# Last phase of a fused attention and mixture-of-experts layer: output banks, table order and scatters regrouped

## What was changed

- The output of the second layer (`y_bank`) lay in one bank of PSUM for all 12 early tiles, and in two banks in turn for the 27 late ones. Now it is in one bank for tiles 0 to 4, and in two in turn from tile 5 on; the wait on the bias sum (`f_s`) is then for that of two tiles before, where it was that of the tile before. Tile 5 also waits for the copy of the last group's logits.
- GpSimd: the eight scatters of the groups 6 and 7 are issued in a row. Before, each of group 6 was followed by a memset of a scratch tile (`apart`), and an early output scatter (`put_early(2)`) with another memset stood between the groups.
- VectorE: group 6 has its scores before its positions; group 7 has its positions before its scores. The bias sums and scalings of the early tiles 3 and 4 stand in other places between the steps of the table.
- ScalarE: two weight copies (`take_early`) stand later in its order.

```diff
+    Y_APART = 5
@@
-        def y_bank(s_early, b):
-            return ps[:, 4 if s_early or b % 2 == 0 else 6, 0:D]
+        def y_bank(shares, b):
+            return ps[:, 4 if shares or b % 2 == 0 else 6, 0:D]
+
+        def shares_y(s):
+            return isinstance(s, int) and s < Y_APART
@@ GpSimd
-            for t in range(TG):
-                scatter(NG - 2, [t])
-                apart()
-            put_early(2)
-            apart()
+            scatter(NG - 2)
             scatter(NG - 1)
-            for s in range(3, EARLY):
+            for s in range(2, EARLY):
                 put_early(s)
                 apart()
@@ ScalarE
             build_scale(NG - 2)
-            take_early(6)
             gate_exp(NG - 1)
             keep_in(5, 5)
+            take_early(6)
             gelu(4, 0)
             build_scale(NG - 1)
+            keep_in(6, 6)
             take_early(7)
-            keep_in(6, 6)
             gelu(5, 1)
@@ TensorE
             def outer(s, b, e):
-                early = isinstance(s, int) and s < EARLY
-                if isinstance(s, int) and s <= EARLY:
+                if shares_y(s):
                     if s > 0:
                         pe.wait_ge(f_s, s)
                 else:
                     pe.wait_ge(f_s, s - 1)
+                if isinstance(s, int) and s == Y_APART:
+                    pe.wait_ge(s_lgs, NG)
                 pe.wait_ge(f_g, s + 1)
@@ VectorE
             scale_add(1, 1, 0)
+            score_sum(NG - 2)
+            score_inverse(NG - 2, False)
             position_rows(NG - 2)
             position_own(NG - 2)
             position_sum(NG - 2)
             position_out(NG - 2)
-            score_sum(NG - 2)
-            score_inverse(NG - 2, False)
             add_bias(2, 2)
             route_max(NG - 1)
             route_below(NG - 1)
             route_first(NG - 1)
-            score_sum(NG - 1)
-            score_inverse(NG - 1, False)
             scale_add(2, 2, 0)
-            add_bias(3, 3)
             position_rows(NG - 1)
             position_own(NG - 1)
             position_sum(NG - 1)
             position_out(NG - 1)
-
+            score_sum(NG - 1)
+            score_inverse(NG - 1, False)
+            add_bias(3, 3)
             early_rest()
             v.tensor_tensor(cnt[:, :], ...).then_inc(s_tab, 1)
             v.tensor_scalar(last_row[:, 0:E], ...).then_inc(s_last, 1)
+            scale_add(3, 3, 0)
             dve.wait_ge(s_tab, 1)
             v.tensor_tensor(full[:, :, :], ...).then_inc(s_tab, 1)
+            add_bias(4, 4)
             dve.wait_ge(s_tab, 2)
             v.tensor_reduce(nt[:, :], full[:, :, :], AX.X, ALU.add).then_inc(s_tab, 1)
-            scale_add(3, 3, 0)
-            add_bias(4, 4)
             dve.wait_ge(s_tab, 3)
```

More of the change, by code:

```diff
@@ L981, in outer @@
                     pe.wait_ge(f_s, s - 1)
+                if isinstance(s, int) and s == Y_APART:
+                    pe.wait_ge(s_lgs, NG)
                 pe.wait_ge(f_g, s + 1)
                 for c_ in range(FC):
-                    last = mm(y_bank(early, b), gT[:, b % 2, c_, :], w2_sb[:, bass.ds(e * (FC * D) + c_ * D, D)],
+                    last = mm(y_bank(shares_y(s), b), gT[:, b % 2, c_, :], w2_sb[:, bass.ds(e * (FC * D) + c_ * D, D)],
                               start=(c_ == 0), stop=(c_ == FC - 1))
@@ L1552, in add_bias @@
                 w = w_early[s] if early else w_slot[b]
-                v.tensor_tensor(y1[:, b % 2, :], y_bank(early, b), w[:, F:F + D], ALU.add).then_inc(f_s, 1)
+                v.tensor_tensor(y1[:, b % 2, :], y_bank(shares_y(s), b), w[:, F:F + D], ALU.add).then_inc(f_s, 1)
             def scale_add(s, b, k):
```

## The computation

```python
x = L0_attn_x                                   # (4, 1024, 128) float32
mod = (_silu(L0_c) @ L0_wmod).reshape(4, 6, 1, -1)
sa, ca, ga, sb, cb, gb = (mod[:, i] for i in range(6))
ga, gb = ...                                    # sign(g) * max(|g|, 0.25)
h = _layernorm(x) * (1 + ca) + sa
x = x + ga * _L0_attn_ref(h, ...)               # block-local linear attention, 8 heads, blocks of 32
h = _layernorm(x) * (1 + cb) + sb
x = x + gb * _L0_ffn_ref(h, ...)

def _L0_ffn_ref(hidden_states, w_red, wg, w1, b1, w2, b2):   # E, D, F = 8, 128, 512
    ...
    gates = softmax(x @ w_red @ wg_n.T)
    idx = argmax(gates)                         # one expert of eight for each token
    scores = take_along_axis(gates, idx[:, None], axis=1)
    h = gelu(x @ w1[e] + b1[e])                 # written for all e; only e = idx is kept
    y = h @ w2[e] + b2[e]
    return y[idx] * scores
```

## Baseline

| | |
|---|---|
| time, median of 3 | 274.21 us (273.72 to 274.88) |
| the profiled execution | 273.41 us, span 271.7 us |
| mean granted TensorE clock | 0.992 of full speed |
| busy, share of the span | PE 91%, DVE 82%, ACT 67%, POOL 59% |
| chain that ended last | PE 56%, DVE 13%, issue 7%, POOL 7%, DMA 3% |

### Profiler output for the unedited kernel

One profiled execution on the slowest core, in us unless ns is written; L12 is line 12 of the kernel. 1 busy time (PEld: TensorE's weight loads), 2 busy tenths in 40 slices (PEclk: granted clock), 3 DMA queues, 4 the chain that ended last, 5 costly groups with the idle time before them and its releaser, 6 DMA issues.

```text
span 271.7 us, 11509 instructions
## 1 busy us (share of the span) xinstructions
PE 246.3 (91%) x4004; PEld 182.2 (67%) x4005; DVE 223.6 (82%) x743; ACT 182.3 (67%) x479; POOL 159.2 (59%) x199
## 2 busy tenths in 40 slices
PE   7699889999999999999999887997788999999960
PEld 3354555666766757667666565777678999999950
DVE  6778899999999999999999999687974776667640
ACT  2865657787687777868777655758866766766730
POOL 4423135174188487595771857786889974455550
PEclk9999999999999999999999999999999999999996
DMA  6910001955407218031040044222466444344300
GB/s 174 259 45 2 2 4 43 307 114 155 127 33 209 82 53 250 17 102 62 2 149 16 12 154 128 110 87 80 160 185 182 131 131 132 117 113 124 114 21 0
DMA packets 21583, 28.44 MB, mean 105 GB/s; under 512 B 3343, under 2 KB 16531, under 8 KB 21536
## 3 DMA queue, kind: packets, MB, share of 16 engines
q1 hardware_dynamic: 17920, 19.26, 25.7%
q0 software_dynamic: 3296, 8.41, 8.7%
q10 hardware_dynamic: 320, 0.13, 0.2%
HBM read 15.38 MB, written 10.64 MB: 96 GB/s over the span
## 4 chain that ended last, share of the span: by engine, by line
PE 56%; DVE 13%; issue 7%; POOL 7%; DMA 3%; SPq 1%; ACT 1%; POOLq 1%; DVEq 0%; ACTq 0%
PE ps L883 14%; PE ps L956 9%; PE ps L984 8%; PE ps L847 6%; PE ps L894 6%; DVE phi L1259 5%; PE ps L908 3%; PE ps L923 2%; POOL sorted_rows L504 2%; DMA rin<-sorted_rows 2%; PE ps L916 2%; PE ps L950 2%; PE ps L935 1%; PE ps L836 1%; POOL out L569 1%
## 5 line engine op out<-in xcount | busy, mean ns | idle before, releaser
L639 ACT ACTIVATE ebuf<-ps 128x512 f32<-128x512 f32 x128 | 69.5, 595 | 29.8 <-PE ps L883 29.5
L1259 DVE SCALAR_TENSOR_TENSOR phi<-ebuf,ps 128x512 f32<-128x512 f32 x128 | 81.1, 675 | 2.6 <-ACT ebuf L639 2.5
L883 PE MATMUL ps<-qk,proj_w 64*128 64x512 f32 x384 | 62.0, 427 | 4.9 <-DVE phi L1259 4.3
L701 ACT ACTIVATE gT<-ps,b_cols 128x128 f32<-128x128 f32 x156 | 44.6, 368 | 17.1 <-PE ps L956 13.9
L984 PE MATMUL ps<-w_sb,gT 128*128 x312 | 42.2, 278 | 4.2 <-DVE y L1553 2.8
L984 PEld LDWEIGHTS ps<-w_sb,gT 128*128 128x128 f32 x312 | 37.9, 192 | 6.1 <-issue 5.9
L883 PEld LDWEIGHTS ps<-qk,proj_w 64*128 64x128 f32 x384 | 31.2, 184 | 15.8 <-issue 4.1
L569 POOL DMA_INDIRECT out<-yo,tok x27 | 27.4, 1013 | 21.5 <-DVE yo L1569 19.0
L504 POOL DMA_INDIRECT sorted_rows<-rec,pos x32 | 32.8, 1024 | 8.5 <-issue 7.5
L894 PEld LDWEIGHTS ps<-phi 128*32 128x32 f32 x2048 | 22.5, 112 | 20.4 <-issue 13.5
L894 PE MATMUL ps<-phi 128*32 128x32 f32 x2048 | 29.6, 199 | 0.2 <-ACT a_sb L652 0.2
(11 more groups left out here) (205 smaller groups left out, 421.6 us busy)
## 6 DMA issues: line engine op xcount, KB each, us to landing
rin<-sorted_rows SPq DMA_DIRECT2D x39, 192.5 KB
vbd<-vals SPq DMA_DIRECT2D x32, 68.0 KB
w1b<-in_L_ffn_w SPq DMA_DIRECT2D x4, 512.0 KB
w_sb<-in_L_ffn_w SPq DMA_DIRECT2D x8, 256.0 KB
sorted_rows<-pad_rec SPq DMA_DIRECT2D x9, 192.5 KB, 6.0
x_all<-in_L_attn_x SPq DMA_DIRECT2D x2, 256.0 KB, 3.5
w1b<-in_L_ffn_b SPq DMA_DIRECT2D x1, 512.0 KB
sorted_rows<-rec,pos POOLq DMA_INDIRECT x32, 2.9
```

Source lines behind the costliest of these rows:

```text
L639: nc.scalar.activation(ebuf[:, h % 2, j, :], x_ps[h % 2][:, j, :], ACT.Exp, scale=1.0 / SHRINK, bias=math.log(SHRINK) - 1.0).then_inc(s_ex ...
L701: last = nc.scalar.activation(gT[:, b, c_, :], h_ps[b][:, j, i * P:(i + 1) * P], ACT.Gelu, bias=b1_cols[:, bass.ds(e * FC + c_, 1)])
L883: last = mm(x_ps[h % 2][:, j, :], proj_w[rows, w_part, h, :], qk_of(g, part, h // HT)[rows, :], start=w_part < part, stop=w_part == part)
L1259: last = v.scalar_tensor_tensor(out=phi[:, h % 4, j, :], in0=ebuf[:, h % 2, j, :], scalar=SHRINK, in1=x_ps[h % 2][:, j, :], op0=ALU.min, o ...
```

## Timing with the edit

Faster: a run takes 0.64% less time than it did.

The changed kernel takes 272.65 us, median of 20 executions (271.18 to 273.89), against 274.38 us for the kernel before, timed beside it (20 executions, 272.93 to 277.17). The ratio is 0.9936 with a 95% interval of 0.9914 to 0.9957: 1.7 us, or 0.6%, faster, with an interval of 1.2 to 2.4 us. The forecast was 2.3 us.

A forecast was written before the change was run, and what follows sets the result against it. The prediction took GpSimd's last eight scatters and tile 12's fetch as the bound, then the early tiles; 1.9 + 0.5 + 0.9 - 1.0 = 2.3 us less gave 271.9 us, range 270.0 to 273.8.

The forecast's parts named there:

- In a row they need 8.8 us instead of 12.2, and they start 0.85 us earlier.: GpSimd's last eight scatters: 3.4 us less from first to last, and group 6's scores no longer wait 0.85 us behind its positions.
- Together tile 12 could be fetched 4.2 us earlier.: Fetch of tile 12 behind the last scatter: shorter scatters and their earlier start together bring it 4.2 us forward.
- The early tiles become the limit, with ScalarE at 2.08 us a tile.: ScalarE, tiles 7 to 11: four tiles take 8.3 us instead of 10.19; 1.9 us of the scatters' gain is lost waiting.
- The size of the terms.: Early tiles: 1.9 us from tiles 7 to 11, 0.5 without copies, 0.9 from tiles 5 and 6, minus 1.0 at tile 5.
- With two output banks TensorE no longer waits for bias sums.: TensorE, early tiles: a second bank ends waits for bias sums behind the table's steps, so four tiles take 1.9 us less.
- The way to a slower time, that unbroken scatters hold up VectorE and let TensorE's clock fall.: VectorE's small steps held up, TensorE idle before tile 4's second layer: about 275.8 us; chance of slower 0.05.

## Afterwards

### Why the prediction came out right, and where its steps were off

The forecast was 271.9 us, 2.3 us faster. The kernel became 1.7 us faster (ratio 0.9936, interval 0.9914 to 0.9957), 272.65 us; by the traces, counted from the turn of the first tile on TensorE to its last second layer, 2.17 us. That tile 12 would be fetched earlier, and that the early tiles would then be the limit, was right. That the sum came out so near is partly luck, since its terms were off in both directions.

**The main cause: eight scatters in a row, which let tile 12 be fetched earlier.** Tile 12 is the first tile that needs the last group's records. With only this part of the change the kernel took 0.992 of the time before, which is all of the timed gain, and 1.61 of the 2.17 us in the traces. With only this part left out the ratio was 0.998, not clear of no gain, and 0.78 us in the traces. And with the scatters in a row but tile 12's fetch held where it had been, the ratio was 0.9997: all of it gone.

**Point by point.**

- *"In a row they need 8.8 us instead of 12.2, and they start 0.85 us earlier."* Right. Counted from the first tile's turn, the last scatter started 4.1 us earlier, against 4.2 forecast.
- *"Together tile 12 could be fetched 4.2 us earlier."* Wrong: the fetch was issued 2.4 us earlier. The forecast carried over the 2.93 us that the last scatter took to land before, where it was the last of four in a row; as the last of eight, with the fetch of an early tile issued beside it, it took 4.6 us. It also left out a second path to the fetch: the table of rows, ready at 197.5 us, and six register loads of row numbers on SyncE, which together took until 201.2 us, the very time at which the last scatter landed. The sum did not suffer, since the early tiles came last in it anyway.
- *"The early tiles become the limit, with ScalarE at 2.08 us a tile."* Right in kind. In the changed kernel's chain of waits no DMA is left there; it runs over ScalarE's GELUs and weight copies. With those copies shortened, the GELU of tile 8 came 0.94 us sooner. But the fetch was forecast to be there 1.9 us before the early tiles were through, and it was only about half a microsecond; with the shortened copies the scatter and the fetch were at once the limit again in the trace.
- *The size of the terms.* From tile 7's GELU to tile 11's I forecast 1.9 + 0.5 = 2.4 us less; it was 1.34 less (10.19 to 8.85). ScalarE did not run at 2.08 us a tile throughout: it waited 0.73 us before tile 8's GELU, with register loads in its queue, and later 0.86 us for TensorE's turn of tile 11. Tile 5's GELU came 0.4 us later, not 1.0 (from the turn of tile 0: 22.78 to 23.16), and from tile 5 to 7 the gain was 1.20, not 0.9. The errors partly cancel: 1.34 + 1.20 - 0.38 = 2.16, against 1.9 + 0.5 + 0.9 - 1.0 = 2.3 forecast.
- *"With two output banks TensorE no longer waits for bias sums."* This is the step that named a wrong cause. The waits did go for the tiles from 5 on: the 1.47 us before tile 5's second layer and the 0.71 us before tile 7's. But they went without the second bank as well. With all early tiles in one bank again, the changed kernel had the same ratio, 0.9936, and up to tile 9 each second layer kept its place. The bias sums had become early enough by themselves: VectorE's new order puts them before the table's steps, and VectorE itself got through those steps sooner. The new order was not needed for the timed gain either. With the scatters in a row, tile 12 is turned 35.58 us after tile 0 with both bank and orders new, at 35.76 with the orders alone, at 36.18 with the banks alone, and at 36.15 with neither, where it was 37.54 before. So the orders are worth about 0.4 to 0.6 us, and the second bank nothing that the traces show. The forecast step holds only for the kernel that keeps the memsets and the spacing: there banks and orders together brought the early tiles through 1.5 us sooner, but TensorE then waited 0.97 us for the fetch.
- *The way to a slower time, that unbroken scatters hold up VectorE and let TensorE's clock fall.* The opposite happened. The memsets between the scatters had been holding VectorE: steps of 4 and 8 elements took 0.49 and 0.56 us and ended as the memset ended, against 0.17 us once it was gone. With only the scatters changed, the table was 0.72 us sooner. That it was the memsets is read from ends that agree; no run took out the memsets and kept the spacing. The trace of the kernel before has it: a step on 8 elements that takes three times as long as its neighbours. TensorE waited 1.31 us before tile 4's second layer in the changed kernel, and its clock stayed at the full 2.4 GHz.

**Why one part could bring most of it.** Before the change two things ended together: the fetch of tile 12 landed at 205.18 us, and TensorE finished the first layer of tile 11 at about 205.1. To move the early tiles alone is worth nothing, as the run with the held fetch shows. To move the fetch alone is worth at most 0.4 us, by an estimate from the traces: a turn can start 0.89 us behind the start of the first layer ahead of it, as in the changed kernel, which gives 204.9 us instead of 205.32. The scatters in a row moved both. The early tiles gained from the memsets that VectorE was rid of. The fetch gained 1.7 us: 0.7 because the last scatter no longer landed behind the loads of row numbers, and 1.0 because the table and those loads came sooner. I had missed what VectorE would gain and expected 0.15% from this part alone; it brought 0.8%.

### What to carry to other kernels

Where a stage starts on several conditions, list each with its time before crediting the removal of one: here the last scatter's landing, the table with its register loads, and the tiles ahead all lay within about half a microsecond of each other after the change, so of the 4.2 us forecast for the fetch only 2.4 came. Operations put in to space DMAs have a cost on their neighbours: look for small VectorE steps that end exactly when a GpSimd row ends. And don't carry the landing time of a DMA over to a stretch where more DMAs run beside it.

### What the runs showed of the hardware

- Scatters of 192.5 KB, issued every 1.26 us: the last of four in a row took 2.8 to 2.9 us to land, the last of eight 4.6 to 5.2 us. In the changed kernel an earlier one of the eight took as little as 3.1 us, and the last was issued together with a fetch of 192.5 KB, so the number in a row is not shown to be the reason. The DMA engines were busy 0.58 of the time from 190 to 200 us before, 0.69 after.
- VectorE's CAST and TENSOR_SCALAR steps took 0.56 and 0.49 us instead of 0.17 beside a GpSimd memset and ended with it. Such steps that started 0.2 us or more into GpSimd's issue of an indirect DMA ended with that issue (0.74 and 0.61 us), while steps that started 0.04 and 0.12 us into one took 0.17 us. Nor does a memset hold every step: a CAST of one element, at 188.49 us in the kernel before and beside a memset, took 0.12 us.
- TensorE's clock differs between executions in code that is the same. In 33 to 36 us TensorE was busy 1.52 of 3 us in both kernels; then the changed kernel's profile shows a granted clock of 0.50, the 1.2 GHz level, and the other 1.00. Of the eight profiles four have such a dip, and they turn tile 0 at 169.00 to 170.20 us, the four without at 167.72 to 168.26. That difference is as large as the effect under study, and it lies ahead of the code that was changed.
- Six loads of a row number into SyncE's registers took 3.8 us (197.49 to 201.26) with their register operations; the loads themselves are 0.26 to 0.77 us each. The Trainium skill, "DMA: Bandwidth & Descriptors", section "Latency and other measured facts", gives about 600 ns as the floor of such a load; the shortest here, 262 ns, is below it, though each one with its register operations took 0.63 us on average.
